# A decoder layer with two attentions: integers rounded on ScalarE, one store of reciprocals a group ahead of the input loads, and a wait of the output product moved to its middle

### What does this kernel compute?

```python
def attention(q, k, v, bias):            # 16 heads; d = 16 in the first, 64 in the second attention
    att = softmax(where(causal, q @ k.T / sqrt(d) + bias, -inf))   # bias: 0, or slope[h] * (i - j)
    return att @ v

x = layernorm(x + attention1(x) @ W_proj + b_proj)
x = layernorm(x + concat(attention2(x, ctx)) @ Wo + bo)
amax = max(abs(x), axis=-1)
x_scale = maximum(amax, 1e-6) / 127.0
x_q = clip(round(x / x_scale), -128, 127)            # int8
x = layernorm(x + (x_q @ weight_q.T) * x_scale * weight_scale + bias)
```

### What does the change do?

Three things. First, VectorE's three quantising passes (divide and add the rounding constant; subtract it and clip below; clip above and cast) become two on VectorE (divide and clip above; clip below and add the rounding constant) and one on ScalarE at step 17, which subtracts the constant and casts. Second, the reciprocals of a group are stored by one transfer of all 128 partitions instead of four of some partitions each, and at the start of a body the spreading loads are issued before the three input loads. Third, the second quarter of the output product waits for the last group's split values in its middle and not ahead of it.

```diff
             def store_recip(i, first):
...
-                rows = recip_dram[o].rearrange("h (q b r) -> b (h q) r", q=QT, r=32)
-                for m in range(4):
-                    sp.dma_start(rows[m, 0:2 * heads], recip_t[32 * m:32 * m + 2 * heads, o]).then_inc(recip_stored[k], 16)
+                sp.dma_start(recip_dram[o].rearrange("h (q b r) -> b (h q) r", q=QT, r=32), recip_t[:, o]
+                             ).then_inc(recip_stored[k], 16)
             def spread_recip(i, first):
...
-                sp.wait_ge(recip_stored[k], 64 * groups_done(i, first))
+                sp.wait_ge(recip_stored[k], 16 * groups_done(i, first))
...
             def body(i):
                 store_recip(i, -4)
+                spread_recip(i, -4)
...
                     sp.dma_start(cT_raw[:], tiles(cT_in[i])).then_inc(cT_loaded, 16)
-                spread_recip(i, -4)
...
+            nc.gpsimd.memset(minus_round[:], -ROUND)
...
+            def take_integers(b):
+
+                act.wait_ge(xq_steps, 4 * b + 3)
+                nc.scalar.activation(xq[:], x_div[:], ACT.Identity, bias=minus_round[:, 0:1]).then_inc(xq_steps, 1)
...
+                    if t == 17 and there(i - 2):
+                        take_integers(i - 2)
...
-                    nc.vector.tensor_scalar(x_div[:, q], x2[:, q], x_inv[:, q:q + 1], ROUND, ALU.mult, ALU.add
+                    nc.vector.tensor_scalar(x_div[:, q], x2[:, q], x_inv[:, q:q + 1], 127.0, ALU.mult, ALU.min
                                             ).then_inc(xq_steps, 1)
...
-                nc.vector.tensor_scalar(x_div[:], x_div[:], ROUND, -128.0, ALU.subtract, ALU.max).then_inc(xq_steps, 1)
-                dve.wait_ge(xq_steps, 4 * b + 3)
-                nc.vector.tensor_scalar(xq[:], x_div[:], 127.0, None, ALU.min).then_inc(xq_steps, 1)
+                nc.vector.tensor_scalar(x_div[:], x_div[:], -128.0, ROUND, ALU.max, ALU.add).then_inc(xq_steps, 1)
...
                 if m == 1:
-                    pe.wait_ge(y2_split, 8 * (i - 2) + 8)
+                    pe.wait_ge(y2_split, 8 * (i - 2) + 6)
...
+                    if m == 1 and n == len(steps) // 2:
+                        pe.wait_ge(y2_split, 8 * (i - 2) + 8)
```

More of the change, by code:

```diff
@@ L249, in build @@
         rel_mask = sb("rel_mask", [P, T])
+        minus_round = sb("minus_round", [P, 1])
         minus_half = sb("minus_half", [P, QT])
@@ L433, in store_recip @@
                     return
-                o, k, heads = out_parity(first), kind_of(first), group_heads(first)
+                o, k = out_parity(first), kind_of(first)
                 sp.wait_ge(recip_turned, out_use(i, first)[0] + 1)
-                rows = recip_dram[o].rearrange("h (q b r) -> b (h q) r", q=QT, r=32)
-                for m in range(4):
-                    sp.dma_start(rows[m, 0:2 * heads], recip_t[32 * m:32 * m + 2 * heads, o]).then_inc(recip_stored[k], 16)
+                sp.dma_start(recip_dram[o].rearrange("h (q b r) -> b (h q) r", q=QT, r=32), recip_t[:, o]
+                             ).then_inc(recip_stored[k], 16)
             def spread_recip(i, first):
```

### Where does the old version spend its time?

One profiled execution on the slowest core, in us unless ns is written; L12 is line 12 of the kernel. 1 busy time (PEld: TensorE's weight loads), 2 busy tenths in 40 slices (PEclk: granted clock), 3 DMA queues, 4 the chain that ended last, 5 costly groups with the idle time before them and its releaser, 6 DMA issues.

```text
span 1120.2 us, 27514 instructions
## 1 busy us (share of the span) xinstructions
PE 994.6 (89%) x8728; PEld 827.2 (74%) x8728; DVE 839.3 (75%) x3363; ACT 707.2 (63%) x2608; POOL 377.7 (34%) x407
## 2 busy tenths in 40 slices
PE   3468989999999999999999999999999999999882
PEld 3356778787878778787877788787877878787752
DVE  2734677878787786978787797878788787878483
ACT  2636767676666767676676767676676767666350
POOL 2531333333242433434243433324243333322321
PEclk9689999999999999999999999999999999999996
DMA  8533241505133150515234150514234150511010
GB/s 271 101 67 58 67 96 40 131 5 123 50 78 95 52 121 9 128 38 112 61 77 96 40 133 8 120 48 103 71 75 98 33 124 10 123 31 40 20 44 15
DMA packets 63087, 84.27 MB, mean 75 GB/s; under 512 B 17632, under 2 KB 48480, under 8 KB 59872
## 3 DMA queue, kind: packets, MB, share of 16 engines
q1 hardware_dynamic: 62512, 82.51, 31.2%
q10 hardware_dynamic: 432, 0.01, 0.0%
HBM read 65.17 MB, written 17.30 MB: 74 GB/s over the span
## 4 chain that ended last, share of the span: by engine, by line
PE 57%; DMA 13%; DVE 12%; SPq 8%; issue 5%; POOL 3%; ACT 2%; DVEq 0%; POOLq 0%; ACTq 0%
PE proj_bank L991 14%; PE probsT_bank L1116 9%; PE proj_bank L999 8%; PE out_bank L1148 7%; PE proj_bank L1079 7%; PE score_bank L1105 6%; DMA recip_dram<-recip_t 5%; DMA recip<-recip_dram 5%; DVE masked L856 4%; PE proj_bank L1006 3%; DMA k_st<-parts_dram 3%; DVE probsT L895 3%; SPq L438 2%; PE score_bank L1098 2%; SPq L471 2%
## 5 line engine op out<-in xcount | busy, mean ns | idle before, releaser
L703 ACT ACTIVATE probs<-masked,neg_max 128x128 f32<-128x128 f32 (+1 forms) x1024 | 457.5, 451 | 273.9 <-DVE neg_max L856 271.5
L895 DVE COPY probsT<-probsT_bank 128x384 f32<-128x384 f32 x512 | 259.7, 548 | 55.4 <-PE probsT_bank L1116 54.5
L1116 PE MATMUL probsT_bank<-ident,probs 128*128 128x128 f32 x1536 | 218.5, 278 | 5.4 <-ACT probs L703 3.8
L703 ACT ACTIVATION_READ_ACCUMULATOR probs<-masked,neg_max 128x1 f32 x1024 | 196.9, 192 | 0.0
L856 DVE CUSTOM_DVE_ANT_0 masked<-score_bank,mask 128x128 f32<-128x128 f32 (+1 forms) x512 | 152.0, 353 | 59.2 <-PE score_bank L1098 58.1
L1116 PEld LDWEIGHTS probsT_bank<-ident,probs 128*128 128x128 f32 x1536 | 172.4, 141 | 31.1 <-issue 15.2
L856 DVE CUSTOM_DVE_ANT_0 masked<-score_bank,rel_mask 128x128 f32<-128x128 f32 (+1 forms) x512 | 152.1, 351 | 42.6 <-PE score_bank L1105 39.7
L1148 PE MATMUL out_bank<-probsT,v 128*32 128x256 f32 (+3 forms) x2048 | 146.8, 333 | 23.3 <-DVE probsT L895 23.3
L1148 PEld LDWEIGHTS out_bank<-probsT,v 128*32 128x32 f32 (+1 forms) x2048 | 92.6, 124 | 80.9 <-DVE probsT L895 31.5
L1105 PE MATMUL score_bank<-k,q 64*128 64x128 f32 (+1 forms) x1024 | 118.5, 350 | 2.2 <-DVE neg_max L856 2.0
L550 POOL CAST y2T_h<-recip 128x512 fp32r<-128x512 f32 x64 | 40.0, 625 | 211.6 <-DVE recip L889 211.6
(11 more groups left out here) (118 smaller groups left out, 2170.8 us busy)
## 6 DMA issues: line engine op xcount, KB each, us to landing
recip<-recip_dram SPq DMA_DIRECT2D x128, 128.0 KB, 3.1
parts_dram<-parts SPq DMA_DIRECT2D x32, 384.0 KB, 3.2
q_st<-parts_dram SPq DMA_DIRECT2D x96, 128.0 KB, 4.5
k_st<-parts_dram SPq DMA_DIRECT2D x96, 128.0 KB, 4.3
xT_raw<-in_xT SPq DMA_DIRECT2D x16, 256.0 KB, 3.1
x_in<-in_x SPq DMA_DIRECT2D x16, 256.0 KB, 2.8
cT_raw<-in_cT SPq DMA_DIRECT2D x16, 256.0 KB, 4.3
recip<-recip_dram SPq DMA_DIRECT2D x128, 32.0 KB, 1.9
```

The source lines that it names most:

```text
L703: done = nc.scalar.activation(probs[:, t % HEAD_SLOTS, lo:hi], masked[:, t % 2, lo:hi], ACT.Exp, bias=neg_max[:, t % 2, q:q + 1], scale=-1 ...
L895: nc.vector.tensor_copy(probsT[:, copy_slot(t)], probsT_bank[t % 2][:, 0:SC]).then_inc(turned_copied, 1)
L1116: done = nc.tensor.transpose(probsT_bank[t % 2][:, c * P:(c + 1) * P], probs[:, t % HEAD_SLOTS, c * P:(c + 1) * P], ident[:])
```

### How fast was the old version?

| what | value |
|---|---|
| timed runs | 1116.17 us (1114.91 to 1116.53) |
| the profiled execution, its span | 1122.2 us, 1120.2 us |
| PE busy | 994.6 us (89%) |
| DVE busy | 839.3 us (75%) |
| ACT busy | 707.2 us (63%) |
| POOL busy | 377.7 us (34%) |
| mean DMA rate | 75 GB/s |

### What was expected?

TensorE was taken as the bound, busy about 56.5 of every 60 us, leaving some 3.6 us idle to win. Savings of 1.3 + 1.5 us a body, 42 us over 15 bodies, counted as 34, gave 1082 us (1067 to 1098).

### What happened to the run time?

Change in run time: -2.5%.

The changed kernel takes 1089.35 us (median of 4 runs, 1084.99 to 1091.89), the kernel before beside it 1116.35 us (1114.91 to 1122.08): a ratio of 0.9745, 95% interval 0.9698 to 0.9791, or 27 us less.

A forecast was written before the change was run, and what follows sets the result against it.

The forecast's parts named there:

- The removed casting pass: VectorE at step 18: taking out its 1.38 us pass moves the probabilities' copy up, saving some 1.3 us of TensorE idle.
- The change of the passes: Quantising passes: VectorE loses a pass of 1.38 us, ScalarE gets one of about 0.67 us.
- The ScalarE pass, 0.67 us: After step 17's exponentials: done near 506.7, just before TensorE wants the integers near 506.8.
- The earlier reciprocals: Last group's chain: values some 3 us earlier, covering TensorE's 1.55 us wait and VectorE's own of about 1.4 us.
- The stacked keys: TensorE's waits for these, with the exponentials, were why only four fifths of the gain was counted.
- The sum, 2.8 us a body: Per body 1.3 + 1.5 us, 42 us over 15 bodies in full stream; four fifths, 34 us, counted.

### Why was the prediction right in its total and wrong in its parts?

The forecast was 1082 us (1067 to 1098), faster with 0.93; measured were 1089.35 us, 27 us less where 34 had been counted. The main cause of the gain is the way of the last group's reciprocals into the output product. With the earlier and fewer transfers and the half-way wait, but the old quantising passes, the kernel takes 1087.47 us (0.9711 of before, interval 0.9672 to 0.9749), no more than with the whole change. Alone, the transfers give 1097.03 us and the half-way wait 1101.10 us. With the whole change TensorE's wait for the last group's split values falls from 1.26 to 0.32 us a body, the largest piece of the 1.70 us by which a body becomes shorter; the waits for stacked keys and row maxima give another 0.64 us.

- **The removed casting pass was to give 1.3 us a body: wrong.** It was read as 1.38 us of VectorE's work. Most of that was a wait for GpSimd, whose sum over a 128x512 tile had begun 0.35 us ahead of it; in the kernel before, where that sum was already over, the same pass took 0.43 us. The pass that stayed met the same sum and grew from 0.43 to 1.49 us, so that TensorE's idle time at step 18 fell from 1.4 to 1.0 us only. When GpSimd's sum was made to wait for that pass, the pass took 0.38 us and the kernel 1080.32 us. The Trainium skill, page "SBUF — State Buffer", section "Who interferes with whom", states that VectorE in some modes and GpSimd share one pair of ports, and that whichever issues first blocks the other. The traces agree in the order of start: with GpSimd 0.07 us ahead VectorE's pass takes 1.49 us and GpSimd's 1.27; with VectorE 0.11 us ahead, 0.43 and 1.45 us.
- **The change of the passes was priced as instructions only: wrong.** It also adds a tensor of one float a partition, declared in the middle. In the compiled program every tensor behind it lies 32 bytes further, and blocks of twelve matrix products from the split activations take 1.52 us on average and not 1.48 us. With the new passes alone TensorE's busy time grows by 0.48 us a body, which eats the 0.37 us that step 18 wins; that kernel measured 1120.85 us, 1.0037 of before (1.0007 to 1.0067). With the tensor declared last and nothing else changed, the products are back at 278 ns from 281 ns, VectorE's pass comes out ahead of GpSimd's again, and the kernel takes 1074.08 us: of the 1.27 us a body that it gains on the change, 0.42 us is TensorE's busy time and 1.04 us the wait at step 18, less 0.19 us of other waits that come back.
- **The ScalarE pass, 0.67 us, would just fit: right.** It takes 0.71 us and ends 1.3 us before TensorE turns its result. The room is there because TensorE still waits at step 18; with the tensor declared last, where that wait is gone, the pass ends 0.14 us before.
- **The earlier reciprocals were to cover the whole wait for the split values, 1.5 us a body: wrong in the step and too large.** The 1.5 us is a mean over all 16 waits, one of 5.7 us at the end among them; in the twelve full bodies the wait was 1.26 us, and 0.94 us of it went. From store to spreading loads it is 2.0 us and not 3.3 us, and VectorE's wait for reciprocals nearly goes. The loads took 2.8 to 2.9 us to land and not the 2.1 us counted on, yet in the body looked at the reciprocals were there 5.4 us after the store and not 7.9 us, which is close to the 3 us forecast. But VectorE multiplies them in at its fixed place behind the copies of its step 5, so with the transfers alone TensorE's wait falls just from 1.3 to 1.0 us a body. The half-way wait, given no price of its own for TensorE, closes most of the rest: with both it is 0.3 us.
- **The stacked keys were counted as a wait that would eat gain: the other way round.** The waits for keys fell from 20.7 to 11.8 us, and with the transfers alone from 3.9 to 0.6 us in the middle 600 us. This evens out the bodies. Their loads stand in the same queue behind a group's store and spread, which with one store take 2.9 us from store to spread and not 4.1 us in the body looked at; that this is the reason was argued and not tested, for with the half-way wait alone, and no change in the queue, the key waits fell too, from 3.9 to 1.1 us.
- **The sum, 2.8 us a body and four fifths of it, 2.2 us: too large, and inside the range in part by luck.** The mean of the twelve full bodies falls by 1.70 us, from 63.68 to 61.98, which is 20.4 us; the rest of the gain lies in the start and the drain. The casting term was worth 0.38 us of wait, which slower products took back; the half-way wait and the keys, which were not in the sum, made up for much of it.

### What carries over to other kernels?

A pass that takes three times its usual duration may be waiting and not working: look at which engine's pass spans it, and for a body in which nothing does, before you count its removal as gain. Here moving that other pass helped where removing the slow one did not. When data is made to arrive earlier, check the consumer's own place in its engine's order, which may be the next limit; splitting the wait at the last reader helped here by itself too. Declare small new tensors behind the large ones where addresses matter, as they did here, and compare the same instructions before and after a change that should not touch them.

### What did the runs show of the hardware that was not expected?

- Shifting matrix operands by 32 bytes in memory went with a slower pace of the products: mean 278 to 281 ns for `x1T_h,wq_l` of 128x256, 1.48 to 1.52 us on average for a block of twelve, at a granted clock of 1.00 in both. In the compiled program the split operand `x1T_h` starts at byte 136896 before (a multiple of 64) and at 136928 after; that the multiple is what counts, and which of the shifted tensors does it, was not tried.
- A lead of a tenth of a microsecond between VectorE and GpSimd decides about 1 us a body (VectorE's pass takes 1.49 or 0.43 us), and with equal bodies it falls the same way in 13 of 16: the median of VectorE's pass over all 16 is 1486 ns in the change and 433 ns with the tensor declared last.
